# Turns and chunks prepared one ahead in the experts and the second feed-forward of a two-layer network

## The chip, the cores and the metric

The kernel runs on one core of a Trainium2 chip. Its time is the time of one execution on the device, in microseconds (us). An engine is named as the profile names it: PE is TensorE's matmuls, PEld its weight loads, DVE is VectorE, ACT is ScalarE, POOL is GpSimd, SP is SyncE, which issues most of the DMAs. L844 is line 844 of the kernel.

## What is computed

Two layers over x of 8 x 1024 tokens of 256 numbers. Each is x + attention(norm(x)) * silu(ffn(norm(x))). The change touches two pieces. One is the experts of layer 0, of which each of the 16 takes the 128 best tokens of each of the 8 sequences, so 1024 tokens:

```python
x_tok = jnp.take_along_axis(hidden_states[:, None, :, :], topk_idx[..., None], axis=2)
g = jnp.einsum('becd,efd->becf', x_tok, Wg)
u = jnp.einsum('becd,efd->becf', x_tok, Wu)
h = jax.nn.gelu(g, approximate=False) * u
eo = jnp.einsum('becf,edf->becd', h, Wd) * topk_w[..., None]
flat = flat.at[flat_idx].add(eo.reshape(-1, d))
```

The other ends layer 0 (x + s * silu(ffn), layernorm) and runs the feed-forward of layer 1 on the result: two shared experts of width 128 and 16 routed ones of width 64, of which each token takes two:

```python
out = jnp.einsum('tnm,nmd->td', jax.nn.silu(gs) * us, wd_s)
probs = jax.nn.softmax(flat @ router_w, axis=-1)
weights, indices = jax.lax.top_k(probs, TOP_K)      # then normed to sum 1, spread to comb[t, e]
h = jax.nn.silu(g) * u * comb[:, :, None]
out = out + jnp.einsum('tem,emd->td', h, wd_r)
```

All of it is in float32 here.

## The kernel before

Nine stages run one after another, with a barrier of all engines between them: project_l0, choose_tokens, attend, run_experts, finish_l0, project_l1, make_decays, delta_rule, finish_l1. Only run_experts (tiles named e_) and finish_l0 (tiles named f_) change. In each, every engine has its own instruction stream in program order; semaphores order the streams among each other. `this(n, per, k)` is the count that a semaphore has after step k of turn n, and `last(n, per, k)` the same one turn before. A loop (`Fori`) is a loop on the chip; `for` in Python is unrolled.

**run_experts** takes 32 turns, n = 2e + g: expert e, half g of the batch (4 x 128 = 512 tokens). In a turn GpSimd gathers the tokens by indirect DMA into xg[g] (L798), two turns ahead; TensorE turns them, eight 128x128 transposes into pT (L836); ScalarE copies pT to xT (L865); for four f TensorE makes the gate products in pG (L844) and the up products in pU (L848), ScalarE applies gelu (L870), VectorE multiplies to hid[f] (L886); TensorE makes the products with wd in pD for four blocks of tokens (L854), VectorE weights them to eo (L892), and GpSimd adds eo to ffn_sum by indirect DMA (L808), then gathers for the turn after next with the same two index buffers. pG, pU and pD have two buffers each, xT has one, pT has one. SP loads the weights of an expert two experts ahead (L789). TensorE's stream in the order of the turn is: transposes, wait for xT, gate and up for four f, wait for hid, pD.

**finish_l0** takes 16 chunks, n = 2b + s, of 512 tokens. TensorE turns the attention's output (L1016), ScalarE copies it to aT (L1077), TensorE multiplies with wo into pA (L1022), VectorE adds the bias (L1113), multiplies with silu(ffn) (L1116, the silu by ScalarE, L1073), adds x (L1117), takes the moments (L1121 to L1126), GpSimd makes the reciprocal deviation (L1000), VectorE norms to xn (L1130), TensorE turns xn (L1028), ScalarE copies it to xnT (L1083), TensorE makes the router's logits in pL (L1035), VectorE and ScalarE make of them the softmax, the two best and their weights c (L1136 to L1158), TensorE turns c (L1043), ScalarE copies it to cT (L1090). For m = 0 to 9, blocks of 128 of the width, TensorE makes gate products in pG (L1048), up products in pU (L1052) and, from m = 2 on, c spread over the width in pC (L1057); ScalarE makes silu (L1093), VectorE multiplies to hid[m] (L1164) and by pC (L1168). Then come the products with wd into pA (L1062) and their silu, go (L1097). pA has two buffers; pT, pG, pU, pC and pL have one. In TensorE's stream all this stands in the order told, chunk after chunk, so that the first gate product of a chunk stands behind the whole preparation of that chunk. SP stores x1 (L978), xnT (L980) and go (L982). GpSimd loads the three inputs of a chunk (L996 to L998) nearly a chunk ahead.

Of the kernel before, what the change touches and what calls it, by code (L numbers as in the profile page):

```python
# [7 lines left out]
P = 128  # L8
# [733 lines left out]
def run_experts(nc, w, xn_d, idx_d, wt_d, ffn_d):  # L742


    D = xn_d.shape[1]
    NE, B = 16, 8
    T = B // 2
# [4 lines left out]
    with ExitStack() as ctx:  # L752
# [4 lines left out]
        idx_e = sb("idx_e", [P, 2, T], U32)  # L757
# [5 lines left out]
        xT = sb("xT", [P, K2, C])  # L763
# [27 lines left out]
        def gather(pool, e, g, turn_after):  # L791

            pool.wait_ge(turned, turn_after)
            pool.tensor_copy(idx_e[:, g], idx[:, g * T:(g + 1) * T, e]).then_inc(idx_staged, 1)
            pool.wait_ge(idx_staged, 1)
            pool.sem_inc(idx_staged, -1)
            for t in range(T):
                pool.indirect_dma_start(out=xg[:, g, t], out_offset=None, in_=xn_d,  # L798
                                        in_offset=bass.IndirectOffsetOnAxis(ap=idx_e[:, g, t:t + 1], axis=0)).then_inc(gathered[g], 16)

        def pool_pair(pool, e2, ends):
            for ep, g, m in pairs:
                n = e2 * 4 + m

                pool.wait_ge(eo_ready, this(n, T))
                pool.sem_inc(add_begun, 1)
                for t in range(T):
                    pool.indirect_dma_start(out=ffn_d, out_offset=bass.IndirectOffsetOnAxis(ap=idx_e[:, g, t:t + 1], axis=0),  # L808
                                            in_=eo[:, g, t], in_offset=None, compute_op=ALU.add).then_inc(added, 16)
                pool.wait_ge(added, (n + 1) * 16 * T)  # L810
                pool.sem_inc(add_ended, 1)
                if not (ends and ep == 1):
                    gather(pool, e2 * 2 + ep + 1, g, this(n, 1))

        @block.gpsimd
        def _(pool):
            pool.sem_inc(add_ended, 1)
            pool.wait_ge(consts_in, 48)
            for g in range(2):
                gather(pool, 0, g, 1)  # L820
            with pool.Fori(0, NE // 2 - 1) as e2:
                pool_pair(pool, e2, False)
            pool_pair(pool, NE // 2 - 1, True)

        @block.tensor
        def _(pe):
# [3 lines left out]
            with pe.Fori(0, NE // 2) as e2:  # L830
                for ep, g, m in pairs:
                    n = e2 * 4 + m
                    pe.wait_ge(gathered[g], (e2 * 2 + ep + 1) * 16 * T)
                    for k in range(K2):
                        for t in range(T):
# [1451 lines left out]
```

## Time and profile before

| | us |
|---|---|
| three runs | 7657.48, 7666.19, 7667.0 (median 7666.19) |
| profiled execution, its own time | 7664.7 |
| its span, first to last instruction | 7662.7 |
| PE busy in the span | 6206.2 (81%) |
| DVE busy | 3921.4 (51%) |
| ACT busy | 3272.7 (43%) |
| POOL busy | 696.4 (9%) |
| mean granted TensorE clock | 0.878 of 2.4 GHz |

The busy time of an engine is the time in which an instruction of it runs; waits, branches and the issuing of DMAs don't count. Matmuls are pipelined, so the busy time of a group can be longer than the distance from its first start to the next group's first start; where the text takes the length of a piece of TensorE's work it takes distances of starts. A float32 matmul stands in the trace as two instructions. The granted clock is 1.00 at 2.4 GHz and 0.50 at 1.2 GHz; the mean of a stretch lies between them.

### The profile page before, as it was taken

To read this page: it belongs to the slowest core of one execution; us is meant where nothing else is said; L and a number is where in the kernel's file an instruction comes from. 1 tells how busy PE (TensorE), PEld (TensorE's weight loads), DVE (VectorE), ACT (ScalarE), POOL (GpSimd) and SP (SyncE) were. 2 spreads that over 40 slices of the span, in tenths; PEclk is the share of its full clock that TensorE was granted. 3 is DMA by queue.
4 is the path that set the end of the run, shared out by engine and by line. 5 is a ranking of instruction groups with operands and counts; after the bars stand their busy time and mean duration, and the time that the engine had idled before them with its cause. 6 is when DMAs were issued, how large, how long until landed. Compare 5 with 4: busy or idle time off the path is not lost. (4 is left out here: it accounts for less than half of the span.)

```text
span 7662.7 us, 109337 instructions
## 1 busy us (share of the span) xinstructions
PE 6206.2 (81%) x35306; PEld 3856.0 (50%) x35306; DVE 3921.4 (51%) x7330; ACT 3272.7 (43%) x6369; POOL 696.4 (9%) x663
## 2 busy tenths in 40 slices
PE   7777479999988888688888887877864888888888
PEld 4444223333334444344454443333323888888887
DVE  2333566666631111222222227777766777777763
ACT  2222147777752222111111116666653655656562
POOL 0000000000013333100000000000000111111110
PEclk8888779999999999899999888888886888888889
DMA  2211122222213333200001113333333333333336
GB/s 80 70 68 68 47 60 58 59 58 59 59 47 66 72 63 65 68 33 33 33 33 36 47 36 93 97 98 94 97 97 99 114 112 119 110 122 110 122 100 228
DMA packets 690011, 599.79 MB, mean 78 GB/s; under 512 B 264400, under 2 KB 572240, under 8 KB 680800
## 3 DMA queue, kind: packets, MB, share of 16 engines
q1 hardware_dynamic: 652896, 517.70, 21.9%
q0 software_dynamic: 36096, 75.52, 4.4%
q8 instruction: 231, 3.78, 0.2%
q14 instruction: 276, 2.26, 0.1%
q10 hardware_dynamic: 512, 0.53, 0.0%
HBM read 362.79 MB, written 230.82 MB: 77 GB/s over the span
## 5 line engine op out<-in xcount | busy, mean ns | idle before, releaser
L708 DVE TENSOR_REDUCE c_mx<-c_p 128x1 f32<-128x512 f32 (+3 forms) x1216 | 756.8, 659 | 340.9 <-PE c_p L576 176.3
L682 ACT ACTIVATE c_pr<-c_p 128x512 f32<-128x512 f32 (+1 forms) x1216 | 663.0, 577 | 321.3 <-PE c_p L590 201.1
L1411 DVE SCALAR_TENSOR_TENSOR g_y<-g_raw,g_taps,g_y 128x512 f32<-128x512 f32 x960 | 650.3, 746 | 10.5 <-DVEq L1410 6.7
L1303 PE MATMUL g_pP<-g_xT,g_wp 128*128 128x512 f32 x1280 | 598.4, 614 | 33.3 <-DMA g_norm_w<-norm_w 18.8
L574 PE MATMUL c_p<-c_ks,c_qs 96*128 96x512 bf16 (+3 forms) x1536 | 490.2, 341 | 102.2 <-DMA c_ks<-queries_keys 48.4
L590 PE MATMUL c_p<-c_qs,c_ks 120*128 120x512 bf16 (+3 forms) x1536 | 470.9, 330 | 45.4 <-ACT c_pr L682 43.2
L1303 PEld LDWEIGHTS g_pP<-g_xT,g_wp 128*128 128x128 f32 x1280 | 245.9, 198 | 357.7 <-issue 262.7
L574 PEld LDWEIGHTS c_p<-c_ks,c_qs 96*128 96x128 bf16 x1536 | 149.5, 98 | 466.3 <-DVE c_mx L708 290.4
L1764 PE MATMUL j_pS<-j_S,j_kq 128*128 128x64 f32 x1024 | 194.0, 368 | 228.0 <-DVE j_S L2051 227.2
L886 DVE TENSOR_TENSOR e_hid<-e_pU,e_gel 128x512 f32<-128x512 f32 x128 | 88.5, 692 | 528.7 <-PE e_pU L848 396.4
L1048 PE MATMUL f_pG<-f_xnT,f_wg 128*128 128x512 f32 x640 | 345.1, 665 | 14.8 <-ACT f_cT L1090 11.8
L844 PE MATMUL e_pG<-e_xT,e_wg 128*128 128x512 f32 x512 | 278.6, 672 | 83.4 <-ACT e_xT L865 83.4
L607 PE MATMUL c_pT<-c_pr,c_vs 128*32 128x512 f32 (+3 forms) x3072 | 331.5, 505 | 0.0
L1164 DVE TENSOR_TENSOR f_hid<-f_pU,f_sil 128x512 f32<-128x512 f32 x160 | 110.6, 692 | 430.4 <-PE f_pU L1052 429.3
L1093 ACT ACTIVATE f_sil<-f_pG 128x512 f32<-128x512 f32 x160 | 95.6, 597 | 525.1 <-PE f_pG L1048 524.9
L1360 ACT COPY g_raw<-g_pP 128x512 f32<-128x512 f32 x320 | 188.0, 588 | 279.4 <-PE g_pP L1303 273.2
L1052 PE MATMUL f_pU<-f_xnT,f_wu 128*128 128x512 f32 x640 | 305.4, 599 | 0.6
L1764 PEld LDWEIGHTS j_pS<-j_S,j_kq 128*128 128x128 f32 x1024 | 184.0, 278 | 234.8 <-issue 179.1
L1062 PE MATMUL f_pA<-f_wd,f_hid 128*128 128x256 f32 x1280 | 280.5, 380 | 13.8 <-DVE f_hid L1168 13.8
L1062 PEld LDWEIGHTS f_pA<-f_wd,f_hid 128*128 128x128 f32 x1280 | 241.9, 190 | 59.2 <-issue 26.9
L848 PE MATMUL e_pU<-e_xT,e_wu 128*128 128x512 f32 x512 | 255.8, 624 | 0.0
L854 PE MATMUL e_pD<-e_wd,e_hid 128*128 128x256 f32 x1024 | 229.6, 382 | 25.1 <-DVE e_hid L886 25.1
(311 smaller groups left out, 12417.0 us busy)
## 6 DMA issues: line engine op xcount, KB each, us to landing
delta_keys_queries<-g_z SPq DMA_DIRECT2D x256, 256.0 KB, 2.3
j_kq<-delta_keys_queries SPq DMA_DIRECT2D x64, 1024.0 KB
j_kf<-delta_keys_queries SPq DMA_DIRECT2D x66, 512.0 KB, 4.5
j_al<-alpha SPq DMA_DIRECT2D x66, 512.0 KB, 4.7
queries_keys<-a_parts SPq DMA_DIRECT2D x64, 384.0 KB, 2.4
delta_values<-g_vn SPq DMA_DIRECT2D x16, 1024.0 KB, 4.3
silu_gate<-g_gate_w SPq DMA_DIRECT2D x16, 1024.0 KB, 6.3
j_v<-delta_values SPq DMA_DIRECT2D x64, 256.0 KB
```

Source lines behind the costliest of these rows:

```text
L574: mm = pe.matmul(o, qs[0:R, e, h + j, q * P:(q + 1) * P], ks[0:R, e, h + j, c:c + width], start=True, stop=not diagonal)
L590: mm = pe.matmul(o, ks[0:R2, g, h + j, k * P:(k + 1) * P], qs[0:R2, g, h + j, c:c + width], start=True, stop=c != k * P)
L607: mm = pe.matmul(pT[j * G:(j + 1) * G, half, c - half * W:c - half * W + width], vs[:, g % 2, k, j, :], pr[:, u % RING, x:x + width], star ...
L682: act.activation(pr[:, u % RING, 0:nh * width], p2[:, u % 3, 0:nh * width], AF.Exp).then_inc(exp_done, 1)
L708: dve.tensor_reduce(mx[:, h:h + nh, q, c // W], p1[:, turns1[u] % 2, 0:nh * width].rearrange("p (j n) -> p j n", j=nh), AX.X, ALU.max).the ...
L844: mm = pe.matmul(pG[:, f % 2], wg[:, ep, k, f, :], xT[:, k, :], start=k == 0, stop=k == K2 - 1)
L1048: mm = pe.matmul(pG[:], wg[:, k, m, :], xnT[:, k, :], start=k == 0, stop=k == K2 - 1)
L1052: mm = pe.matmul(pU[:], wu[:, k, m, :], xnT[:, k, :], start=k == 0, stop=k == K2 - 1)
L1062: mm = pe.matmul(pA[:, t % 2, 0:D], hid[:, m, t * P:(t + 1) * P], wd[:, m, :], start=m == 0, stop=m == M - 1)
L1303: mm = pe.matmul(pP[:, m % 2], wp[:, k, m, :], xT[:, s, k, :], start=k == 0, stop=k == K2 - 1)
L1411: dve.scalar_tensor_tensor(y[:, m % 4], raw[:, m % 4, tap:C + tap], taps[:, m, tap:tap + 1], y[:, m % 4], ALU.mult, ALU.add).then_inc(tile ...
L1764: mm = pe.matmul(pS[:, 0, h * V:(h + 1) * V], kq[:, s, h, 0, :], S[:, b, h, :], start=True, stop=True)
```

## The change

Both stages get a shifted loop: an engine's stream of turn n holds, between its products, the preparation of turn n+1.

- run_experts: xT has two buffers, the indices four. TensorE turns the tokens of the next turn between the last up product and the wait for hid. VectorE copies pT to xT, after its last hid and before eo; ScalarE keeps gelu alone. GpSimd gathers for the turn after next ahead of the wait for eo instead of behind the adds. The wait of eo for the adds is eased by one turn (add_ended begins at 2). The last turns are peeled from the loops.
- finish_l0: xnT has two buffers. In chunk n TensorE turns att of chunk n+1 between gate and up of m = 0, makes the output products at m = 1 (two) and m = 2 (two), turns xn at m = 6 and makes the logits at m = 8. VectorE's steps stand behind hid of that m: the copy to aT at 0, the bias at 1 and 2, the residual at 3, moments at 4, norm at 5, the copy to xnT at 6, the logits' shift at 8 and the choice of experts behind m = 9. ScalarE's silu of the sums stands behind silu of m = 0 and the exponential behind that of m = 9; the copies of pT are VectorE's. The wait for cT moves from ahead of the gate product of m = 2 to ahead of its spread product. SP stores x1 and xnT of the next chunk ahead of go of the present one. The first chunk is prepared ahead of the loops, the last two chunks are peeled.

The core of the diff (the bodies of residual, moments, norm, shift and choose hold the lines of before, unchanged but for their indents):

```diff
-        idx_e = sb("idx_e", [P, 2, T], U32)
+        idx_e = sb("idx_e", [P, 4, T], U32)
...
-        xT = sb("xT", [P, K2, C])
+        xT = sb("xT", [P, 2, K2, C])
...
+            def gather(e2, m):
+                e2, m = e2 + m // 4, m % 4
+                ep, g, _ = pairs[m]
+                pool.tensor_copy(idx_e[:, m], idx[:, g * T:(g + 1) * T, e2 * 2 + ep]).then_inc(idx_staged, 1)
+                pool.wait_ge(idx_staged, 1)
+                pool.sem_inc(idx_staged, -1)
...
+            def step(e2, m, ahead):
+                if ahead:
+                    pool.wait_ge(turned, this(n, 1))
+                    gather(e2, m + 2)
                 pool.wait_ge(eo_ready, this(n, T))
...
                 pool.sem_inc(add_ended, 1)
-                if not (ends and ep == 1):
-                    gather(pool, e2 * 2 + ep + 1, g, this(n, 1))
-        @block.gpsimd
-        def _(pool):
-            pool.sem_inc(add_ended, 1)
+            pool.sem_inc(add_ended, 2)
...
+            def turn(e2, m):
+                e2, m = e2 + m // 4, m % 4
+                ep, g, _ = pairs[m]
+                pe.wait_ge(gathered[g], (e2 * 2 + ep + 1) * 16 * T)
+                for k in range(K2):
+                    for t in range(T):
+                        mm = pe.transpose(pT[:, k, t * P:(t + 1) * P], xg[:, g, t, k * P:(k + 1) * P], ident[:])
+                mm.then_inc(turned, 1)
+            def step(e2, m, ahead):
+                ep, g, _ = pairs[m]
+                n = e2 * 4 + m
+                if g == 0:
+                    pe.wait_ge(w_in[ep], e2 * 48 + 48)
+                pe.wait_ge(xT_ready, this(n, 1))
+                for f in range(NF):
...
+                        mm = pe.matmul(pU[:, f % 2], wu[:, ep, k, f, :], xT[:, g, k, :], start=k == 0, stop=k == K2 - 1)
+                    mm.then_inc(u_made, 1)
+                if ahead:
+                    turn(e2, m + 1)
+                pe.wait_ge(hid_ready, this(n, NF))
...
+            turn(0, 0)
+            with pe.Fori(0, NE // 2 - 1) as e2:
+                for m in range(4):
+                    step(e2, m, True)
...
-                act.wait_ge(turned, this(n, 1))
-                act.wait_ge(u_made, last(n, NF))
-                for k in range(K2):
-                    cp = act.copy(xT[:, k], pT[:, k])
-                cp.then_inc(xT_ready, 1)
...
+            def keep_turned(n, g):
+                dve.wait_ge(turned, this(n, 1))
+                for k in range(K2):
+                    cp = dve.tensor_copy(xT[:, g, k], pT[:, k])
+                cp.then_inc(xT_ready, 1)
...
+                if ahead:
+                    keep_turned(n + 1, 1 - g)
+                dve.wait_ge(wt_staged, this(n, 1))
+                dve.wait_ge(add_ended, last(n, 1))
...
-        xnT = sb("xnT", [P, K2, C])
+        xnT = sb("xnT", [P, 2, K2, C])
...
+        def chunks(eng, step):
+            with eng.Fori(0, B - 1) as b:
+                for s in range(2):
+                    step(b, s, True)
+            step(B - 1, 0, True)
+            step(B - 1, 1, False)
+        def first(b, s):
+            return isinstance(b, int) and b * 2 + s == 0
+        def following(b, s):
+            return b + (s + 1) // 2, (s + 1) % 2
...
+            def step(b, s, ahead):
+                if ahead:
+                    store_tokens(*following(b, s))
+                sp.wait_ge(go_ready, this(b * 2 + s, T))
+                sp.sem_inc(stores_begun, 1)
+                sp.dma_start(gt[b, s], go[:]).then_inc(go_stored, 16)
+            store_tokens(0, 0)
+            chunks(sp, step)
...
+            with pool.Fori(0, B - 1) as b:
+                for s in range(2):
+                    pool.wait_ge(x1_ready, this(b * 2 + s, 1))
+                    load(b + 1, s)
+                    deviation(*following(b, s))
+            deviation(B - 1, 1)
...
+            def output(b, s, t):
+                n = b * 2 + s
+                if t == 0:
+                    pe.wait_ge(aT_ready, this(n, 1))
+                if t >= 2:
+                    pe.wait_ge(o_used, this(n, T, t - 1))
+                elif not first(b, s):
+                    pe.wait_ge(go_ready, last(n - 1, T, T - 1 + t))
+                for k in range(K2):
+                    mm = pe.matmul(pA[:, t % 2, 0:D], aT[:, k, t * P:(t + 1) * P], wo[:, k, :], start=k == 0, stop=k == K2 - 1)
+                mm.then_inc(o_made, 1)
...
+            def logits(b, s):
+                n = b * 2 + s
+                pe.wait_ge(xnT_ready, this(n, 1))
+                pe.wait_ge(cT_ready, last(n, 1))
...
+            def step(b, s, ahead):
+                n = b * 2 + s
+                nb, ns = following(b, s)
+                for m in range(M):
+                    if m == MS:
+                        pe.wait_ge(c_ready, this(n, 1))
                         for t in range(T):
...
+                    if ahead and m == 0:
+                        turn_attended(nb, ns)
+                    if ahead and m in (1, 2):
+                        output(nb, ns, 2 * m - 2)
+                        output(nb, ns, 2 * m - 1)
+                    if ahead and m == 6:
+                        turn_normed(nb, ns)
+                    if ahead and m == 8:
+                        logits(nb, ns)
+                    pe.wait_ge(hid_ready, this(n, M, m))
+                    for k in range(K2):
...
+                    if m >= MS:
+                        if m == MS:
+                            pe.wait_ge(cT_ready, this(n, 1))
+                        pe.wait_ge(c_used, this(n, M - MS, m - MS))
...
+                if ahead:
+                    exponentials(nb, ns)
+                act.wait_ge(go_stored, last(n, 16))
+                for t in range(T):
+                    act.wait_ge(d_made, this(n, T, t + 1))
...
+            def keep_attended(b, s):
+                n = b * 2 + s
+                dve.wait_ge(att_turned, this(n, 1))
+                dve.wait_ge(o_made, last(n, T))
+                for k in range(K2):
+                    cp = dve.tensor_copy(aT[:, k], pT[:, k])
+                cp.then_inc(aT_ready, 1)
...
+            def keep_normed(b, s):
+                n = b * 2 + s
+                dve.wait_ge(xn_turned, this(n, 1))
+                if not first(b, s):
+                    dve.wait_ge(u_made, last(n - 1, M))
+                    dve.wait_ge(xnT_stored, last(n - 1, 16))
+                for k in range(K2):
+                    cp = dve.tensor_copy(xnT[:, s, k], pT[:, k])
+                cp.then_inc(xnT_ready, 1)
+            pl = pL[:, 0:T * NE].rearrange("p (t e) -> p t e", t=T)
+            wide = [P, T, NE]
...
+            def step(b, s, ahead):
+                n = b * 2 + s
+                nb, ns = following(b, s)
+                dve.wait_ge(d_made, last(n, T))
...
+                    if ahead:
+                        if m == 0:
+                            keep_attended(nb, ns)
+                        if m in (1, 2):
+                            add_bias(nb, ns, 2 * m - 2)
+                            add_bias(nb, ns, 2 * m - 1)
+                        if m == 3:
+                            residual(nb, ns)
+                        if m == 4:
+                            moments(nb, ns)
+                        if m == 5:
+                            norm(nb, ns)
+                        if m == 6:
+                            keep_normed(nb, ns)
+                        if m == 8:
+                            shift(nb, ns)
+                if ahead:
+                    choose(nb, ns)
+            keep_attended(0, 0)
+            for t in range(T):
+                add_bias(0, 0, t)
+            residual(0, 0)
+            moments(0, 0)
+            norm(0, 0)
+            keep_normed(0, 0)
+            shift(0, 0)
+            choose(0, 0)
+            chunks(dve, step)
```

## Rows read from the trace of the kernel before

**Rows 1.** Busy us by stretch: window, length, each engine, PEclk, DMA share, GB/s
```profile
2230.00:3110.00 880.00, 755.45 (x2304) 431.70 (x2304) 155.66 (x287) 192.89 (x256) 331.15 (x286) 0.93 0.31 66
3160.00:4553.00 1393.00, 1186.44 (x3585) 655.75 (x3585) 391.42 (x1069) 226.92 (x367) 47.14 (x57) 0.92 0.10 33
...
3968.00:4025.00 57.00, 55.40 (x163) 28.93 (x162) 11.76 (x17) 6.50 (x12) 0.00 (x0) 1.00 0.00 0
...
2644.00:2653.50 9.50, 6.89 (x20) 3.52 (x19) 0.65 (x2) 4.24 (x5) 6.33 (x4) 0.82 0.37 41
```

**Rows 2.** Waits in the experts: us in total, times, longest us
```profile
PE e_pG L844 <- ACT e_xT L865: 83.4, 32, 2.6
```

**Rows 3.** Order of time, experts: start us, us, engine, line, count, [idle before]
```profile
2259.53 7.17 PE L854 MATMUL e_pD<-e_wd,e_hid 128*128 128x256 f32 x32 [0.78 <-DVE e_hid L886]
...
2648.27 2.94 PE L844 MATMUL e_pG<-e_xT,e_wg 128*128 128x512 f32 x4 [2.60 <-ACT e_xT L865]
...
2653.50 1.88 PE L844 MATMUL e_pG<-e_xT,e_wg 128*128 128x512 f32 x4
...
2662.08 1.88 PE L848 MATMUL e_pU<-e_xT,e_wu 128*128 128x512 f32 x4
...
2664.75 7.17 PE L854 MATMUL e_pD<-e_wd,e_hid 128*128 128x256 f32 x32 [0.79 <-DVE e_hid L886]
...
2671.76 1.04 PE L836 MATMUL e_pT<-e_ident,e_xg 128*128 128x128 f32 x8
...
2675.39 2.76 PE L844 MATMUL e_pG<-e_xT,e_wg 128*128 128x512 f32 x4 [2.60 <-ACT e_xT L865]
...
3095.37 7.17 PE L854 MATMUL e_pD<-e_wd,e_hid 128*128 128x256 f32 x32 [0.78 <-DVE e_hid L886]
```

**Rows 4.** Order of time, second feed-forward: columns as in rows 3
```profile
3848.33 1.04 PE L1016 MATMUL f_pT<-f_ident,f_att 128*128 128x128 f32 x8
...
3937.76 1.04 PE L1016 MATMUL f_pT<-f_ident,f_att 128*128 128x128 f32 x8
...
3940.39 3.71 PE L1022 MATMUL f_pA<-f_wo,f_aT 128*128 128x256 f32 x16 [1.59 <-ACT f_aT L1077]
...
3944.69 1.23 DVE L1116 TENSOR_TENSOR f_x<-f_x,f_ffn 128x1024 f32<-128x1024 f32 x1
...
3950.75 1.45 DVE L1130 TENSOR_SCALAR f_xn<-f_x,f_mv,f_rstd 128x256 f32<-128x256 f32 x4 [1.15 <-POOL f_rstd L1000]
...
3952.26 1.97 PE L1028 MATMUL f_pT<-f_ident,f_xn 128*128 128x128 f32 x8 [8.15 <-DVE f_xn L1130]
...
3955.54 3.60 PE L1035 MATMUL f_pL<-f_wr,f_xnT 128*128 128x16 f32 x16 [1.32 <-ACT f_xnT L1083]
...
3958.98 3.76 PE L1048 MATMUL f_pG<-f_xnT,f_wg 128*128 128x512 f32 x4
...
3974.58 1.98 PE L1048 MATMUL f_pG<-f_xnT,f_wg 128*128 128x512 f32 x4
...
3976.40 1.88 PE L1052 MATMUL f_pU<-f_xnT,f_wu 128*128 128x512 f32 x4
...
3978.21 1.12 PE L1057 MATMUL f_pC<-f_cT,f_spread 16*128 16x512 f32 x2
...
3979.26 1.98 PE L1048 MATMUL f_pG<-f_xnT,f_wg 128*128 128x512 f32 x4
...
4025.65 1.04 PE L1016 MATMUL f_pT<-f_ident,f_att 128*128 128x128 f32 x8
...
4540.42 17.53 PE L1062 MATMUL f_pA<-f_wd,f_hid 128*128 128x256 f32 x80 [0.86 <-DVE f_hid L1168]
```

**Rows 5.** Durations of operations (busy us, mean ns), a GpSimd wait, and a DMA's landing
```profile
2673.30 1.62 POOL L808 DMA_INDIRECT ffn_sum<-e_eo,e_idx_e  x1 [11.42 <-DVE e_eo L892]
...
L323 DVE COPY a_fo<-a_pQ 128x256 f32<-128x256 f32 x64 | 27.2, 425 | 95.9 <-PE a_pQ L224 95.9
...
L886 DVE TENSOR_TENSOR e_hid<-e_pU,e_gel 128x512 f32<-128x512 f32 x128 | 88.5, 692 | 528.7 <-PE e_pU L848 396.4 <-ACT e_gel L870 132.4
...
e_wd<-Wd SPq DMA_DIRECT2D x16, 512.0 KB, 6.2
```

More of the change, by code:

```diff
@@ L895, in finish_l0 @@
+            keep_turned(0, 0)
+            with dve.Fori(0, NE - 1) as e:
+                for g in range(2):
+                    step(e, g, True)
+            for g in range(2):
+                step(NE - 1, g, g < 1)
 def finish_l0(nc, x, w, att_d, ffn_d, x1_d, xnT_d, gate_d):
@@ L1116, in _ @@
-                    after(dve, dve_step, dve.tensor_tensor(x1[:], x1[:], ffn[:, s], ALU.mult))
-                    dve.tensor_tensor(x1[:], x1[:], xin[:, s], ALU.add).then_inc(x1_ready, 1)
-                    dve.wait_ge(x1_ready, this(n, 1))
-                    for t in range(T):
-                        st = dve.bn_stats(stats[:, t], x1[:, t])
-                    after(dve, dve_step, st)
-                    for t in range(T):
-                        st = dve.bn_aggr(mv[:, t], stats[:, t])
@@ new lines, in add_bias, with residual, moments @@
+                dve.tensor_tensor(x1[:, t], pA[:, t % 2, 0:D], bo[:], ALU.add).then_inc(o_used, 1)
+            def residual(b, s):
+                n = b * 2 + s
+                dve.wait_ge(o_used, this(n, T))
+                dve.wait_ge(silu_ready, this(n, 1))
+                after(dve, dve_step, dve.tensor_tensor(x1[:], x1[:], ffn[:, s], ALU.mult))
+                dve.tensor_tensor(x1[:], x1[:], xin[:, s], ALU.add).then_inc(x1_ready, 1)
+            def moments(b, s):
+                n = b * 2 + s
+                dve.wait_ge(x1_ready, this(n, 1))
+                for t in range(T):
+                    st = dve.bn_stats(stats[:, t], x1[:, t])
+                after(dve, dve_step, st)
+                for t in range(T):
+                    st = dve.bn_aggr(mv[:, t], stats[:, t])
+                after(dve, dve_step, st)
+                dve.tensor_scalar_add(veps[:], mv[:, :, 1], 1e-5).then_inc(var_ready, 1)
@@ new lines, in step @@
+            def step(b, s, ahead):
+                n = b * 2 + s
+                nb, ns = following(b, s)
+                dve.wait_ge(d_made, last(n, T))
+                for m in range(M):
+                    dve.wait_ge(u_made, this(n, M, m + 1))
+                    dve.wait_ge(silu_done, this(n, M, m + 1))
+                    dve.tensor_tensor(hid[:, m], pU[:], sil[:, m % 2], ALU.mult).then_inc(hid_ready, 1)
+                    if m >= MS:
+                        dve.wait_ge(hid_ready, this(n, M, m + 1))
+                        dve.wait_ge(c_made, this(n, M - MS, m - MS + 1))
+                        dve.tensor_tensor(hid[:, m], pC[:], hid[:, m], ALU.mult).then_inc(c_used, 1)
+                    if ahead:
[16 more added lines that the diff above has]
+                    choose(nb, ns)
```

359 lines of the change are left out of this document (155 added, 204 removed).

## The prediction

> **What bounds the kernel now.** I read the busy time by stage first. The experts [rows 1] hold 880 us and the second feed-forward 1393 us of the 7662.7 us span; in both TensorE is busy for 85% of the stage and every other engine for under 38%. So TensorE's queue sets both stages, and only what takes time out of that queue counts. The other stages, some 5390 us, have no edit.
>
> The waits and the order of time say what that is. One turn of the experts [rows 2, 3]: TensorE stands 2.60 us for xT, 32 times, 83.4 us in all; that is the chain "transposes end, ScalarE loads a table and copies pT, products start". The first eight matmuls after the wait take 2653.50 - 2648.27 = 5.23 us, where the same eight take 2 x 1.716 = 3.43 us later (five groups of four from 2653.50 to 2662.08): 1.80 us more. In that stretch the granted clock is 0.82, a mix of the levels 1.2 and 2.4 GHz, against 1.00 in a stretch without long waits [rows 1]. So a wait is paid twice. A third wait, 0.79 us (0.95 with the pipeline, 2662.08 + 1.72 to 2664.75), stands before the products into pD, for the last hid.
>
> A chunk of the second feed-forward [rows 4]: from the transposes of att at 3937.76 to the first gate product at 3958.98 pass 21.22 us in a chain over all engines (bias, residual, moments, norm: 3944.69 to 3952.20 on VectorE), and TensorE stands 8.15 us of it for xn alone. The chunks' period alternates: 3848.33 to 3937.76 is 89.43, to 4025.65 is 87.89; mean 88.66. Inside the later products nothing waits long: gate, up and spread of one m take 3979.26 - 3974.58 = 4.68 us, in a stretch at clock 1.00.
>
> **The change, experts.** The gather of turn n+2, the transposes of n+1 and the copy into a doubled xT leave the head of the turn. TensorE's queue per turn then is: eight groups x 1.716 = 13.73; eight transposes, 1.04; the products into pD up to what follows, 2671.76 - 2664.75 = 7.01 [rows 3]. I add 0.2 for two places with a wait (the gate group behind one has its successor after 1.82 instead of 1.716 us, [rows 4]). Sum 21.98, taken as 22.0.
> The 2.60 us go: pT is copied while TensorE works 7 us on pD. The copies move from ScalarE to VectorE, which has no such row. Below: 0.425 each, the price of half the width from PSUM; above: 0.692 doubled, 1.38 [rows 5]. I take 0.69, since at 128x256 a two-input operation and a copy cost the same 0.425. VectorE finishes hid 0.9 us after the last up group, the two copies 1.4 us later, while pD's first result comes after 1.04 + 1.75 = 2.8 us: no cost, and at twice the price 3.7 us, where the first eo would be a microsecond late, which the second pD buffer takes up. The 0.95 us go too, since the transposes, 1.04, lie in that gap. The 1.80 us of slow clock go with the wait before them. 27.12 - 22.0 = 5.1; over the stage the period is (3095.37 - 2259.53)/31 = 26.96 [rows 3], so 4.96 a turn, over 31 turns 154 us. Bounds: 21.8 a turn without my 0.2 (160 us); if the 0.95 stays, 22.9 (125 us).
> What is late next? GpSimd: its chain of adds, landing and gathers has 11.42 us of idle before it [rows 5] in a turn of 27.1, so 15.7 us are work; that fits into 22 with 6 us to spare. The gather now stands before the wait for eo, with the previous turn's adds ahead of it as before, and has until the end of the following turn's up products, over 15 us after it ends. The expert weights, 512 KB each, land in 6.2 us [rows 5] and have two turns, 44 us.
>
> **The change, second feed-forward.** Of the 21.22 us, TensorE's own work stays and is spread over m = 0, 1, 2, 6 and 8. I lay a chunk out on TensorE (durations from [rows 4]):
> ten gate and up pairs at 4.68 - 1.05 = 3.63: 36.3; eight spread products, 1.05 each: 8.4; transposes of att 1.04 and of xn 1.04 at full clock, with 0.1 each: 2.3; output products 4 x 0.865 = 3.46 (16 matmuls in the 3.71 of the row) and 0.2: 3.7; logits 3958.98 - 3955.54 = 3.44 and 0.1: 3.5; transposes of c: 0.6; products into pA 17.3 (17.53 less the last one's tail) and the gap before them for the last hid, 0.93: 18.2. That is 73.0.
> Then two new waits. At m=1 the outputs wait for aT: gate, transposes, up and hid 0 (1.8 + 1.1 + 1.8 + 0.8) end 5.5 us into the chunk, VectorE's two copies (1.4) at 6.9, TensorE is there at 6.5: 0.45. At m=6 the transposes wait for xn: the spread product of m=5 ends at 31.6 by the same layout, VectorE's product of hid 5 with it at 32.4, the norm 1.45 later, at 33.9, while TensorE is there after the gate product of m=6, at 33.4: 0.5. Behind the waiting transposes stand the up products of m=6, and hid 6 with them. Short like this, they don't lower the clock (0.93 before pA leaves the stretch at 1.00). The rest has cover: residual and moments (2.6 and 2.3 of the 7.5 from 3944.69 to 3952.20) fall after m=3 and m=4, each in VectorE's three free microseconds of a pair, and reach the next hid no more than 0.2 us late, with 2 us to spare before TensorE asks for it. The choice runs beside the 17 us of pA: VectorE's busy time is 391.4/16 = 24.5 a chunk [rows 1], 18 x 0.692 = 12.5 are hid, 7 are norm and sums, about 5 the choice. With the two copies it is 26 of 74. ScalarE loses the copies and waits for nothing new.
> Sum 73.0 + 0.95 = 73.95; saved 88.66 - 73.95 = 14.7; over the 15 chunks that are prepared inside another, 221 us. The first chunk's preparation stands as before. Bounds: 72.8 without waits and my tenths (238 us); with copies of 1.38 and the wait for xn a microsecond longer, 76 (190 us).
> SP's stores of the next x1 and xnT are moved ahead of the store of go: they wait for m=3 and m=6, long before go is ready. GpSimd's loads follow an x1_ready as before and have more than a chunk to land. The peeled chunks and turns are new code; I put nothing to 3 us on it.
>
> Sum: 154 + 221 = 375 off the profiled execution's 7664.7 gives 7290. The median of the three runs, 7666.2, is 1.5 above that execution; I leave 7290.
>
> **Where the notes speak against it.** In the stretches without a wait over a microsecond the clock stays at 1.00 though gaps of 0.1 to 0.9 us recur [rows 1, 4]. The Trainium skill (TensorE: Matmul & The Clock Gate, "A second HAM failure mode: psum-queue depth-cycling") says that micro-idles between matmul groups that cycle through PSUM buffers can make the clock swing between its levels. By that rule the interleaved chunk, with more waits, could fall back to 1.2 GHz; the trace disagrees so far, for the single-buffered pG and pU have just such gaps. It is the last rival below.
> The same skill (SBUF — State Buffer, the box on "DVE blocks DMA") says that fp32 copies by VectorE within SBUF keep GpSimd from writing descriptors. The copies moved here read PSUM, and no run here shows that case; were it to hold, GpSimd's spare time would have to take it, and the sum would stay.
>
> **Rivals.**
> 1. Forecast, both stages bound by TensorE's stream at full clock: 7290 (7262 to 7320). 74%.
> 2. VectorE's fixed order shows: the inserted steps delay hid, aT and xn more than laid out, and the transposes don't fill the 0.95 in the experts. Experts save 125, chunks 190 or less (at 78 us a chunk, 160): 7350 to 7380. For it: xn is ready after TensorE asks even in my layout. Against: VectorE has two thirds of the time free. 16%.
> 3. GpSimd or the transfers bind the experts: were its chain of 15.7 us to grow past 27 in the closer order, that stage saves nothing: 7664.7 - 221 = 7444. Against: same instructions, same order, 6 us spare. 5%.
> 4. Slower: the clock falls in the closer stream and stays at 1.2 GHz. A matmul there takes twice (1.80 us lost by 3.43 of work). The two stages after the change are 32 x 22 + 16 x 74 = 1888 us; from 375 us of work at the low level on (a fifth of it) all gain is gone; at two fifths the time is 7664.7 + 375 = 8040. For it: only the swings after long waits. Against: 1.00 over 57 us of dense work. 3%.
> The change doesn't do what it says (a wait in the wrong place keeps turn and preparation in series): near 7660. 2%.
>
> 80% range: from my low bounds of both, 7664.7 - 160 - 238 = 7267, less 7 for what I may have rounded up, 7260, to rival 2's 7350. It leaves out the upper part of 2, and 3 and 4. This kernel's time can be told from no change at about 0.2%, 15 us. Faster 0.96, same 0.01 (half of the last case), slower 0.03.
>
> **What would show it.** In the trace after: expert turns of 22.0 us; no wait for e_xT, no ScalarE copy; the first four e_pG matmuls of a turn in about 1.9 us as the later ones; clock near 1.00 in both stages. Chunks of 74 us; waits of some 0.5 us each for aT and xn; before pA still 0.9. Wrong if TensorE waits over 1 us at m=1 or m=6, if e_pD still waits for e_hid, if GpSimd stops waiting for e_eo, or if matmuls stand at twice their time in the middle of a stage.

## The result

The kernel after the change takes 7247.48 us (median of 4 runs, 7237.31 to 7249.39) against 7663.69 us before (4 runs): a ratio of 0.9449 with a 95% interval of 0.9437 to 0.9460. That is 416 us less. The forecast was 375 us less, 7290 us, with a range of 7260 to 7350: the direction and most of the size are right, but the time lies 13 us under the range.

### The profile page after: what moved, and what is told of

Its sections match the earlier page's. It is cut to its first block and busy times, and to the rows that moved or that the text cites. A ratio compares the mean times of both kernels' runs of the same rounds, so it can differ in the third digit from the quotient of the medians.

```text
span 7247.4 us, 109176 instructions
## 1 busy us (share of the span) xinstructions
PE 6090.4 (84%) x35306; PEld 3809.6 (53%) x35306; DVE 3988.6 (55%) x7458; ACT 3163.6 (44%) x6208; POOL 697.7 (10%) x663
## 5 line engine op out<-in xcount | busy, mean ns | idle before, releaser
L1121 PE MATMUL f_pG<-f_xnT,f_wg 128*128 128x512 f32 x640 | 314.3, 614 | 0.0
L671 ACT ACTIVATE c_qs<-c_pM,c_consts 24x512 bf16<-24x512 bf16 x256 | 173.4, 680 | 171.5 <-PE c_pM L648 165.2
L854 PE MATMUL e_pG<-e_xT,e_wg 128*128 128x512 f32 x512 | 242.5, 596 | 1.5 <-DVE e_xT L894 1.5
L858 PE MATMUL e_pU<-e_xT,e_wu 128*128 128x512 f32 x512 | 240.9, 593 | 0.0
```

Of the source, the lines that this page charges most:

```text
L854: mm = pe.matmul(pG[:, f % 2], wg[:, ep, k, f, :], xT[:, g, k, :], start=k == 0, stop=k == K2 - 1)
L1121: mm = pe.matmul(pG[:], wg[:, k, m, :], xnT[:, s, k, :], start=k == 0, stop=k == K2 - 1)
```

## The profile after

Lines of the page of the kernel after: the busy time of each engine, then the busy share of TensorE and the granted clock in 40 slices.

```profile
span 7247.4 us, 109176 instructions
...
PE 6090.4 (84%) x35306; PEld 3809.6 (53%) x35306; DVE 3988.6 (55%) x7458; ACT 3163.6 (44%) x6208; POOL 697.7 (10%) x663
...
PE   7777649999998999799999887878737888888888
...
PEclk8888869999999999899999988888867888888888
```

The busy time of each engine in the two changed stages of the kernel after (window, length, PE, PEld, DVE, ACT, POOL, clock, DMA share, GB/s), which answers to [rows 1]:

```profile
2230.00:2940.00 710.00, 697.33 (x2304) 417.77 (x2304) 196.59 (x351) 117.51 (x160) 327.11 (x283) 0.99 0.38 82
3000.00:4170.00 1170.00, 1128.12 (x3661) 624.26 (x3662) 424.19 (x1162) 204.56 (x325) 46.51 (x55) 0.99 0.13 43
```

The experts need 710 us where they had 880, the second feed-forward 1170 where it had 1393. TensorE is busy for 98% and 96% of them instead of 85%, and the clock is 0.99 in both instead of 0.93 and 0.92.

TensorE's waits in the kernel after: who waited for whom, us in total, times, longest. They answer to [rows 2] and to the waits named in [rows 4]. The last line is of the kernel before.

```profile
PE e_pG L854 <- DVE e_xT L894: 1.5, 1, 1.5
PE e_pD L866 <- DVE e_hid L905: 0.8, 1, 0.8
...
PE f_pA L1145 <- DVE f_hid L1294: 13.8, 16, 0.9
...
PE f_pT L1097 <- DVE f_xn L1237: 11.7, 16, 8.2
...
PE f_pA L1089 <- DVE f_aT L1203: 5.9, 15, 1.1
...
PE f_pT L1028 <- DVE f_xn L1130: 132.2, 16, 8.3
```

The wait for xT was met 32 times and is met once, in the first turn; so is the wait for the last hid, in the last turn, which has no next turn to prepare. In the second feed-forward the wait for xn fell from 132 us to 11.7, of which 8.2 is the first chunk's.

One turn of the experts in the order of time, TensorE alone (start, us, engine, line; answers to [rows 3]):

```profile
2260.68 7.17 PE L866 MATMUL e_pD<-e_wd,e_hid 128*128 128x256 f32 x32
2267.70 1.88 PE L854 MATMUL e_pG<-e_xT,e_wg 128*128 128x512 f32 x4
2269.41 1.88 PE L858 MATMUL e_pU<-e_xT,e_wu 128*128 128x512 f32 x4
...
2281.43 1.04 PE L842 MATMUL e_pT<-e_ident,e_xg 128*128 128x128 f32 x8
2282.38 7.17 PE L866 MATMUL e_pD<-e_wd,e_hid 128*128 128x256 f32 x32
```

The turn is 2282.38 - 2260.68 = 21.70 us: eight groups from 2267.70 to 2281.43 (13.73, 1.716 each), the transposes 0.95, pD 7.02. Each piece starts as the one before it ends, so no order of the same pieces would be shorter.

A chunk of the second feed-forward (answers to [rows 4]); x1, x2 and so on count matmuls:

```profile
3572.91 1.88 PE L1121 MATMUL f_pG<-f_xnT,f_wg 128*128 128x512 f32 x4
3574.63 1.04 PE L1077 MATMUL f_pT<-f_ident,f_att 128*128 128x128 f32 x8
3575.50 1.88 PE L1134 MATMUL f_pU<-f_xnT,f_wu 128*128 128x512 f32 x4
3577.22 1.88 PE L1121 MATMUL f_pG<-f_xnT,f_wg 128*128 128x512 f32 x4
3579.44 1.99 PE L1089 MATMUL f_pA<-f_wo,f_aT 128*128 128x256 f32 x8 [0.34 <-DVE f_aT L1203]
3581.27 1.88 PE L1134 MATMUL f_pU<-f_xnT,f_wu 128*128 128x512 f32 x4
...
3603.77 1.98 PE L1121 MATMUL f_pG<-f_xnT,f_wg 128*128 128x512 f32 x4
3605.98 1.09 PE L1097 MATMUL f_pT<-f_ident,f_xn 128*128 128x128 f32 x8 [0.23 <-DVE f_xn L1237]
...
3616.28 1.85 PE L1106 MATMUL f_pL<-f_wr,f_xnT 128*128 128x16 f32 x16
3617.98 1.96 PE L1134 MATMUL f_pU<-f_xnT,f_wu 128*128 128x512 f32 x4
...
3624.56 1.12 PE L1140 MATMUL f_pC<-f_cT,f_spread 16*128 16x512 f32 x2
3626.54 17.53 PE L1145 MATMUL f_pA<-f_wd,f_hid 128*128 128x256 f32 x80 [0.86 <-DVE f_hid L1294]
3643.90 1.88 PE L1121 MATMUL f_pG<-f_xnT,f_wg 128*128 128x512 f32 x4
```

From gate product to gate product it is 3643.90 - 3572.91 = 70.99 us, forecast 73.95. The waits are where they were forecast: the outputs start 3579.44 - (3577.22 + 1.72) = 0.50 late for aT, the transposes of xn 3605.98 - (3603.77 + 1.82) = 0.39 late, and 0.93 stay ahead of pA. What is shorter than forecast are TensorE's own pieces. The logits above all take 3617.98 - 3616.28 = 1.70 us; [rows 4] have 3.44 for them.

The kernel after has both prices in itself. The first chunk is still prepared in the old order, with TensorE standing 8.21 us for xn and 1.38 for xnT ahead of its logits:

```profile
2998.68 3.60 PE L1106 MATMUL f_pL<-f_wr,f_xnT 128*128 128x16 f32 x16 [1.38 <-DVE f_xnT L1247]
3002.12 3.76 PE L1121 MATMUL f_pG<-f_xnT,f_wg 128*128 128x512 f32 x4
```

There they take 3.44 us, and the granted clock from 2998.70 to 3002.10 is 0.50; from 3616.30 to 3618.00, in the chunk above, it is 1.00.

## Experiments

The theory to be tested: both gains are TensorE's time. The long waits were paid twice, once as themselves and once in matmuls at 1.2 GHz behind them, and the miss of the forecast is that I carried prices of the slow level, the logits' first, into a stream that runs at 2.4 GHz. Rivals: the copies' new engine makes the gain; the short logits are an effect of overlap and not of the clock; the stages influence each other. Times of variants are medians; "before" on the same chips was 7667.5 to 7669.8 us.

### Each stage alone

```diff
 # experts_only: run_experts of after, finish_l0 of before
 # ffn_only:     run_experts of before, finish_l0 of after
```

> The shifted loop in the experts alone, the second feed-forward as before. Theory: the two stages' gains are independent. The trace after the change has an expert turn at 2282.38 - 2260.68 = 21.70 us against a mean of 26.96 before, so 31 x 5.26 = 163 us less: about 7503 against 7666. Rival: part of this gain is given back later (the stage behind sees another state of the chip or of the DMA queues): over 7515.

> The shifted loop in the second feed-forward alone. Theory: the chunk takes 3643.90 - 3572.91 = 70.99 us against 88.66, 15 x 17.67 = 265 us less: about 7401. Rival as in the run with the experts alone: over 7415. The two gains together should be the whole, 415 to 428.

Measured: 7507.12 us (0.9802, interval 0.9781 to 0.9823) and 7407.96 us (0.9666, 0.9650 to 0.9683), so 160 and 260 us less. Their sum, 420, is the whole (416 in the first runs, 422 in a later set). Within what these runs can tell, the stages are independent and nothing is given back.

### Waits filled with transposes that nobody uses, order of before

```diff
+                    for _ in range(20):
+                        pe.transpose(pU[:, 1, 0:128], ident[:], ident[:])
                     if g == 0:
                         pe.wait_ge(w_in[ep], e2 * 48 + 48)
                     pe.wait_ge(xT_ready, this(n, 1))
...
                     mm.then_inc(att_turned, 1)
+                    for _ in range(12):
+                        pe.transpose(pU[:, 0:128], ident[:], ident[:])
...
+                    for _ in range(64):
+                        pe.transpose(pU[:, 0:128], ident[:], ident[:])
                     pe.wait_ge(xn_ready, this(n, 1))
...
                     mm.then_inc(xn_turned, 1)
+                    for _ in range(10):
+                        pe.transpose(pU[:, 0:128], ident[:], ident[:])
```

> The kernel before, with transposes of the identity into a PSUM bank that nobody uses at that time, put where TensorE waits: 20 in the experts ahead of the wait for xT, and in the second feed-forward 12 behind the transposes of att, 64 ahead of the wait for xn, 10 ahead of the wait for xnT. They compute nothing that is used. The waits stay; only TensorE isn't idle in them. Theory (a wait is paid twice, and the second price is the clock): the expert turn falls from 27.12 by the 1.80 us to about 25.3 (31 x 1.8 = 56 us in all), the logits from 3.44 to about 1.7 us, the transposes of xn from 1.6 to 0.9, the first gate and up group to 3.6 to 4.1, so a chunk falls by 3.5 to 4.5 us, 15 x 4 = 60 us: 7550 altogether. Rival (the slow matmuls and logits come of something else, such as weights that are not loaded ahead behind a wait): no gain, 7666, or slower where the filling ends late.

Measured: 7571.19 us, 96 less than before, with 2016 more transposes and every product waiting for the same event as before. In the trace of this variant the expert turn is 25.43 us, 1.69 less than 27.12, in all 31 turns.

The kernel before has the same comparison in itself. In 28 of its 31 turns, counted from one group into pD to the next, the clock fell behind the wait for xT (27.1 us a turn); in the other three (the 10th, 20th and 29th turn) it didn't, behind the same wait:

```profile
2487.23 1.98 PE L844 MATMUL e_pG<-e_xT,e_wg 128*128 128x512 f32 x4 [2.61 <-ACT e_xT L865]
...
2476.60:2502.00 25.40, 22.02 (x72) 12.90 (x72) 4.87 (x9) 6.03 (x8) 10.41 (x9) 1.00 0.26 41
```

The eight matmuls behind that wait take 2490.76 - 2487.23 = 3.53 us instead of 5.23, and the turn is 25.44, as in the variant. So the clock's share is 1.7 us of a turn, and the wait alone doesn't decide whether it falls. This is why the mean period of before is 26.96 and not 27.12.

In the second feed-forward of the variant:

```profile
3622.08 1.09 PE L1034 MATMUL f_pT<-f_ident,f_xn 128*128 128x128 f32 x8 [1.29 <-DVE f_xn L1138]
...
3624.49 1.96 PE L1043 MATMUL f_pL<-f_wr,f_xnT 128*128 128x16 f32 x16 [0.22 <-ACT f_xnT L1091]
3626.30 1.96 PE L1056 MATMUL f_pG<-f_xnT,f_wg 128*128 128x512 f32 x4
...
3630.30 1.98 PE L1056 MATMUL f_pG<-f_xnT,f_wg 128*128 128x512 f32 x4 [0.33 <-ACT f_sil L1101]
3634.07 1.98 PE L1060 MATMUL f_pU<-f_xnT,f_wu 128*128 128x512 f32 x4 [1.78 <-DVE f_hid L1172]
```

The logits stand in their old place, behind the same copy, and take 3626.30 - 3624.49 = 1.81 us. In the kernel before the 3.4 us of the logits have this row (columns as in [rows 1]):

```profile
3955.50:3958.90 3.40, 3.36 (x16) 3.36 (x16) 0.00 (x0) 1.28 (x1) 0.00 (x0) 0.50 0.92 340
```

A clock of 0.50: the price of 3.44 was that of 1.2 GHz, and the overlap has no part in it. The chunk shrank by 2.6 us (mean period 86.06), less than the 3.5 to 4.5 expected. The last row of that fence tells why: with TensorE earlier, the up product of m = 1 waits 1.78 us for hid, which stands on VectorE behind the choice of experts. In the kernel before that product starts as soon as hid is there as well, so a part of the slow clock was hidden behind the choice; the shifted loop takes both away.

### Who copies, and where

```diff
 # copy_by_vector_old_order, experts of the kernel before
-                for k in range(K2):
-                    cp = act.copy(xT[:, k], pT[:, k])
-                cp.then_inc(xT_ready, 1)
...
+                    dve.wait_ge(turned, this(n, 1))
+                    for k in range(K2):
+                        cp = dve.tensor_copy(xT[:, k], pT[:, k])
+                    cp.then_inc(xT_ready, 1)
                     dve.wait_ge(d_made, last(n, T) + 3 * T)
...
 # copy_by_scalar_new_order, experts of the kernel after, behind gelu of f = 3
+            def keep_turned(n, g):
+                act.wait_ge(turned, this(n, 1))
+                for k in range(K2):
+                    cp = act.copy(xT[:, g, k], pT[:, k])
+                cp.then_inc(xT_ready, 1)
```

> The kernel before with one edit in the experts: VectorE copies pT to xT in place of ScalarE, at the same place in the order. Theory (the gain in the experts comes from the order, not from the engine that copies): the wait for xT loses ScalarE's table load but stays, from 2.60 to about 1.53 us (the first turn after the change has that wait); if the clock still falls behind it, 31 x 1.07 = 33 us less, 7633; at most 1.8 more a turn if the shorter wait leaves the clock high, 7577. Rival (the copy's engine made most of the gain): down by 100 us or more, to under 7566.

> The kernel after the change with the copies pT to xT of the experts back on ScalarE, behind gelu of f = 3, with its table loads. Theory (any engine is hidden under the 7 us of pD): the same as after, 7247, within 5 us. Rival (VectorE's copy matters): the turn lengthens by the table load of 1.28 us or more, 31 x 1.3 = 40 us, 7287.

Measured: 7594.19 us (0.9905, 0.9890 to 0.9920), 76 less than before, and 7239.40 us (0.9439, 0.9426 to 0.9452), which can't be told from the kernel after. TensorE in the first variant:

```profile
2629.94 1.04 PE L836 MATMUL e_pT<-e_ident,e_xg 128*128 128x128 f32 x8
2632.43 1.98 PE L844 MATMUL e_pG<-e_xT,e_wg 128*128 128x512 f32 x4 [1.46 <-DVE e_xT L878]
2634.25 1.88 PE L848 MATMUL e_pU<-e_xT,e_wu 128*128 128x512 f32 x4
...
2656.73 1.98 PE L844 MATMUL e_pG<-e_xT,e_wg 128*128 128x512 f32 x4 [1.47 <-DVE e_xT L878]
```

The turn is 24.30 us, in all 31 turns, and the granted clock over them is 1.00. The wait is 1.46 instead of 2.60, and the group behind it takes 1.82. So 1.1 us of wait took 2.8 us of time with it. In the old order the engine of the copy matters for half of the stage's gain; in the new one it doesn't, since the copy has 7 us of cover. My expectation had 7577 at the lowest for the case that the clock stays up. That case came, at 7594: over the stage the turn is 26.96 - 24.29 = 2.67 us shorter, 83 us in all, as three turns had no slow clock to lose.

### Transposes behind the wait for hid

```diff
-                if ahead:
-                    turn(e2, m + 1)
                 pe.wait_ge(hid_ready, this(n, NF))
+                if ahead:
+                    turn(e2, m + 1)
```

> The kernel after the change with the experts' transposes of the next turn behind the wait for the last hid instead of ahead of it. Theory (the transposes fill the 0.95 us gap ahead of pD, and a gap this short leaves the clock high): the turn goes from 21.70 to 22.5 to 22.7 us, 31 x 0.9 = 28 us more, 7275. Rival (the gap isn't a real loss): the same as after, 7247.

Measured: 7281.41 us (7271.5 to 7283.3), 34 more than after. Its trace has this turn at 2627.55 - 2604.93 = 22.62 us, 0.92 more, and the wait in front of the transposes:

```profile
2604.93 1.88 PE L854 MATMUL e_pG<-e_xT,e_wg 128*128 128x512 f32 x4
...
2619.72 1.09 PE L842 MATMUL e_pT<-e_ident,e_xg 128*128 128x128 f32 x8 [0.89 <-DVE e_hid L905]
2620.64 7.07 PE L866 MATMUL e_pD<-e_wd,e_hid 128*128 128x256 f32 x32
2627.55 1.88 PE L854 MATMUL e_pG<-e_xT,e_wg 128*128 128x512 f32 x4
```

From the first group into pD to the last the stage takes 699.2 us instead of 672.5: 27 us, 0.86 a turn, is the share of the place of the transposes in the gap; the rest of the 34 lies outside that stretch. The granted clock over it is 1.00, so it doesn't fall behind these waits of 0.9 us.

### The logits doubled, and a surprise

```diff
+                for _ in range(2):
-                for t in range(T):
-                    for k in range(K2):
-                        mm = pe.matmul(pL[:, t * NE:(t + 1) * NE], xnT[:, s, k, t * P:(t + 1) * P], wr[:, k, :],
-                                       start=k == 0, stop=k == K2 - 1)
+                    for t in range(T):
+                        for k in range(K2):
+                            mm = pe.matmul(pL[:, t * NE:(t + 1) * NE], xnT[:, s, k, t * P:(t + 1) * P], wr[:, k, :],
+                                           start=k == 0, stop=k == K2 - 1)
```

> The kernel after the change with the router's logits computed twice over in the same place (same result). Theory (at the full clock 16 such matmuls take 1.70 us, and TensorE's queue is the bound with nothing hidden): 16 x 1.70 = 27 us more than after, 7275. Rival (they take 3.44 us, as before the change, and 1.70 in the trace after is an effect of the overlap with the neighbours): 16 x 3.44 = 55 us more, 7302. Rival (there is slack at m=8): no change, 7247.

Measured: 7299.65 us (7294.4 to 7308.6), 52 more than after. By the number alone the rival with 3.44 a set would have it. The trace says otherwise. Both sets together take 3.49 us, as expected. The chunks' periods, from one first transpose of att to the next, are 73.6, 77.8, 72.8, 74.5, 76.1 us and so on, where 72.8 is 70.99 + 1.79: behind the first one, 3 of 14 are 72.8 to 73.0 and 11 are 1.7 to 5.0 us longer. One of the long ones:

```profile
3122.88 3.64 PE L1107 MATMUL f_pL<-f_wr,f_xnT 128*128 128x16 f32 x32
3126.37 2.98 PE L1135 MATMUL f_pU<-f_xnT,f_wu 128*128 128x512 f32 x4
3129.28 2.07 PE L1141 MATMUL f_pC<-f_cT,f_spread 16*128 16x512 f32 x2
3131.27 3.78 PE L1122 MATMUL f_pG<-f_xnT,f_wg 128*128 128x512 f32 x4
```

The windows of the logits and of the 8.4 us behind them, in the same variant:

```profile
3122.90:3126.40 3.50, 3.50 (x34) 3.50 (x32) 0.00 (x0) 0.60 (x1) 0.00 (x0) 1.00 0.02 5
3126.40:3134.80 8.40, 8.40 (x12) 2.78 (x12) 1.74 (x4) 0.00 (x0) 0.00 (x0) 0.55 0.00 0
```

TensorE is busy all the time in both, and no wait stands there. Yet the clock goes to 0.55, mostly the level of 1.2 GHz, behind the run of matmuls with 16 columns. Neither theory nor rivals had this. The new one: in this stream a run of such matmuls can lower the clock as a wait does. Two controls tell it from other effects of the doubled work, one with the second set moved away, one with the second set made of full columns:

```diff
 # logits_twice_apart: one set at m = 8, the other at m = 9
-                    if ahead and m == 8:
-                        logits(nb, ns)
+                    if ahead and m in (8, 9):
+                        logits(nb, ns, count=m == 9)
...
 # gate_twice
-                    for k in range(K2):
-                        mm = pe.matmul(pG[:], wg[:, k, m, :], xnT[:, s, k, :], start=k == 0, stop=k == K2 - 1)
+                    for _ in range(2 if ahead and m == 8 else 1):
+                        for k in range(K2):
+                            mm = pe.matmul(pG[:], wg[:, k, m, :], xnT[:, s, k, :], start=k == 0, stop=k == K2 - 1)
```

`count` lets only the second set count up the semaphore; VectorE's shift stands behind m = 9 in the first of the two.

> The kernel after the change with the logits computed twice, once at m = 8 and once at m = 9, with 4.7 us of other products between them. Computed twice in a row they cost 52 us, not 27, and the chunks took 72.8 to 77.8 us. Theory (one run of 3.5 us of matmuls with 16 columns makes the clock fall in most chunks; each half alone doesn't): every chunk at 72.8 us, 15 x 1.8 = 27 us more than after. Rival (the amount of such work in a chunk counts, or something else in the doubled kernel): still 45 us or more.

> The kernel after the change with the gate product of m = 8 computed twice in a row (4 more matmuls of 512 columns, 1.72 us) ahead of the logits: nearly the same added time as the second set of logits, but with all columns. Theory: 15 x 1.72 = 26 us more than after and no chunk with a fallen clock. Rival (any lengthening at m = 8 costs double, because the choice or the shift then comes late): 45 us or more, as with the logits twice in a row.

Measured, beside the kernel after run again on that chip:

> The kernel after the change, beside its variants on the same chip: 7237 to 7250.

after 7245.92 (7241.2 to 7251.6), sets apart 7260.11 (7259.6 to 7268.7), gate twice 7267.98 (7261.8 to 7270.5). The periods in the traces are even: 72.79 us in the one (70.99 + 1.80), 72.71 in the other (70.99 + 1.72), and the clock is 1.00 over 1023 us of either. So such work costs 26 to 27 us in the stage (15 x 1.72 or 1.80) when it is apart or has all its columns, and neither the amount of thin work nor the longer m = 8 lowers the clock. The whole time of the variant with the sets apart is only 14 us above after; the stages behind it, which are the same code, came out shorter in these runs (below).

### A better placing

```diff
                     mm.then_inc(u_made, 1)
+                    if ahead and m in (1, 2):
+                        output(nb, ns, 2 * m - 2)
+                        output(nb, ns, 2 * m - 1)
+                    if ahead and m == 6:
+                        turn_normed(nb, ns)
...
+                if ahead:
+                    logits(nb, ns)
                 pe.wait_ge(c_used, this(n, M - MS))
...
-                        if m == 8:
-                            shift(nb, ns)
                 if ahead:
+                    shift(nb, ns)
                     choose(nb, ns)
```

The same pieces are taken out of their places ahead of up.

> The kernel after the change, in the second feed-forward with the pieces of the next chunk moved behind the up products: the output products behind up of m = 1 and 2, the transposes of xn behind up of m = 6, the logits behind m = 9, in the gap ahead of pA; VectorE's shift stands behind m = 9 too. Theory (what is left of waits in a chunk is 0.50 for aT, 0.39 for xn and 0.93 ahead of pA, each paid once): 15 x 1.82 = 27 us less than after, 7220. Rival (the shift, the exponential with its table load and the choice come too late for c of the next chunk, or hid is late for up): no gain or slower, 7247 or more.

Measured: 7226.11 us (7217.8 to 7232.9; 0.9418, 0.9406 to 0.9431), 21 less than after instead of 27. Behind the first chunk's preparation TensorE waits only once, for the last hid of all (0.9 us), but 6 of the 14 periods behind the first are 70.70 us and 8 are 69.01, mostly in turns. Two windows of this variant, each from the start of the logits, the first in a short chunk, the second in a long one:

```profile
3543.30:3548.00 4.70, 4.70 (x30) 4.36 (x30) 2.31 (x12) 1.54 (x2) 0.00 (x0) 1.00 0.00 0
3612.30:3617.00 4.70, 4.70 (x25) 4.16 (x25) 2.29 (x12) 1.54 (x2) 0.00 (x0) 0.75 0.00 0
```

In the new place the logits follow directly on the spread product, which has 16 rows; the run of thin matmuls is 2.9 us instead of 1.7, and in the longer chunks the clock falls behind it, in the shorter ones not. What decides between the two is open. The last variant parts the run:

```diff
 # logits_split: beside the placing above
+                    if ahead and m == 9:
+                        logits(nb, ns, range(2))
                     pe.wait_ge(hid_ready, this(n, M, m))
...
                 if ahead:
-                    logits(nb, ns)
+                    logits(nb, ns, range(2, T))
                 pe.wait_ge(c_used, this(n, M - MS))
```

> As the variant with the pieces behind the up products, but the logits are halved: blocks 0 and 1 between gate and up of m = 9, blocks 2 and 3 behind the spread product of m = 9. With the pieces behind up the chunks took 69.01 and 70.70 us in turns; in the longer ones the granted clock is 0.78 and 0.81 behind the logits, though TensorE is busy all the time. Theory (a run of matmuls with few columns or rows, spread product and then all logits, lowers the clock as a wait does): with the halves apart every chunk takes about 69.2 us, 15 x 1.8 = 27 us less than after. Rival (the swings come of something else, such as the table loads or the end of the loop): the longer chunks stay, 15 to 20 us less than after.

Measured: 7215.35 us (7207.5 to 7219.7; 0.9410, 0.9397 to 0.9423), 31 less than after on the same chip; the runs of the two don't overlap. All chunks take 69.05 us and the clock is 1.00 over a whole chunk:

```profile
3300.00:3369.00 69.00, 69.00 (x229) 38.98 (x228) 26.73 (x72) 11.85 (x19) 3.39 (x4) 1.00 0.14 46
```

TensorE is busy for all 69 us. This is the fastest of all kernels here.

## Why the prediction was off

- **The bound (TensorE's queue in both stages)**: right. The stages alone save 160 and 260 us, the forecast had 154 and 221.
- **Experts, sum of a turn**: the step of 0.2 us for two waits was wrong; a satisfied wait there costs nothing visible. Transposes to pD are 0.95, not 1.04. 21.70 instead of 22.0: 31 x 0.3 = 9 us.
- **Experts, what goes**: right in each part. The wait of 2.60, the 0.95 and the slow clock are gone (the 1.80 stood in 28 of 31 turns, which the mean period of 26.96 already held); the copies take 1.29 us together (1.38 forecast) under 7 us of pD. The share of the clock was measured by itself (1.69 of 1.80), that of the gap too (0.92 of 0.95 in the turn shown).
- **Second feed-forward, the step that failed**: the layout of the chunk took its pieces from [rows 4] as they stood, and the logits stood there at the low level. The term "logits 3.44 and 0.1: 3.5" measured 1.70: 15 x 1.8 = 27 us, the largest part of the miss. In the experts I had reckoned with the slow clock for the products behind a wait, and for the transposes of the chunk I had written "at full clock"; for the logits I did not look at the clock of their window, which is 0.50 in the row above. In the chunks of the kernel after it is 1.00.
- **The same chunk, small terms**: 1.14 for each transposing measured 0.87 and 0.93, 0.6 for c 0.43 and 3.7 for the outputs 3.56, together 0.8; two pairs without a spread product took 3.44 to 3.45 each and not 3.63, 0.4. My tenths for waits were all too many where TensorE finds the event already come. Forecast 73.95, measured 70.99: 15 x 2.96 = 44 us.
- **The waits in the chunk**: 0.45 and 0.5 forecast, 0.50 and 0.39 measured; 0.93 ahead of pA as forecast.
- **The range**: its low bound took the extras away but kept the logits at 3.44, so it could not reach the measured time. Its sum is also 0.3 too high: 73.0 without my tenths (0.5) is 72.5, not 72.8, which moves the low bound of the range by only 5 us, to 7255, still above the 7247. A bound is only one if each term in it is at its own bound.
- **Sum**: 9 + 44 = 53 us more than forecast, in stages; 416 instead of 375 in the whole. The difference of 12 lies outside these sums; 9.8 of it lie from the first product of project_l1 to the end (3086.0 before, 3095.8 after), in stages that weren't changed. In the profiled executions project_l1 takes 1135 us before and 1141.5 after, but 1130 in the kernel after run again:

```profile
4576.00:5711.00 1135.00, 898.06 (x2596) 390.74 (x2596) 829.10 (x1964) 734.22 (x1376) 10.84 (x15) 0.89 0.32 95
```

```profile
4151.00:5292.50 1141.50, 916.08 (x2596) 397.92 (x2596) 829.39 (x1964) 734.64 (x1376) 10.85 (x15) 0.88 0.31 94
```

```profile
4153.00:5283.00 1130.00, 907.76 (x2596) 394.59 (x2596) 829.06 (x1964) 734.70 (x1376) 10.86 (x15) 0.88 0.32 95
```

  The first is before, the second after, the third after again. From the first product of that stage to the end the executions of all kernels here take 3080 to 3099 us, with no relation to what was changed ahead of it. That it is the phase in which the clock swings in that stage is likely and not shown.
- **The rivals**: VectorE's order did not show (0.89 us a chunk in all, as laid out). GpSimd's chain has 5.5 us of idle left a turn, as worked out. The fall of the clock in a dense stream did not come in the kernel after, 0.99 in both stages with all its short waits. The Trainium skill (TensorE: Matmul & The Clock Gate, "A second HAM failure mode: psum-queue depth-cycling") has the clock swing with micro-idles between groups; the trace of the kernel after disagrees, with 1.00 from 3572.90 to 3643.90. But a fall in a dense stream did come in two variants, by a way that I hadn't listed.

## What to carry to other kernels

Price a piece that moves at the clock of the place it goes to: look up the granted clock of the window in which its duration was read, before it becomes a term of a sum. Where TensorE waits some 2 us again and again, count the matmuls behind the wait too; shortening the wait may give back more than its own length. When small work is tucked into gaps, look at the clock behind it: here thin matmuls lined up one behind another lowered it in some chunks, and the same matmuls between full ones didn't.

## What the runs showed of the hardware

- The granted clock fell with TensorE busy without a break, behind 3.5 us of matmuls with 16 columns (0.55 over the next 8.4 us in the chunk shown; 11 of 14 periods are longer for it), and in 6 of 14 chunks behind 2.9 us of matmuls with 16 rows and then 16 columns (0.75 over 4.7 us). Behind 1.7 us of them it stayed at 1.00 in all 15 chunks of the kernel after that are prepared in the new order. Busy time doesn't show it; the clock of a window does.
- Waits of 2.60 us for xT brought the low clock in 28 of 31 turns and left it at 1.00 in 3; waits of 1.46 us in the same place did so in none, nor did waits of 0.9 us ahead of the transposes. What sets the three turns and the spared chunks apart was not tried.
- In the experts the groups start 1.716 us apart, each behind a wait whose event has come: such a wait cost TensorE nothing there. In the second feed-forward a gate group behind a spread product still takes 1.82 us; why was not tried.
